# Zeroing the key stacks by halves on two engines, setting the values' ones later, and a new order of the steps

### What is the reference?

```python
def _L0_xattn_ref(value, key, query, mask, ...):        # value = key = ctx, query = x
    v, k, q = (t.reshape(B, -1, HEADS, HEAD_DIM) @ w for t, w in ...)
    scores = jnp.einsum('bqhd,bkhd->bhqk', q, k)
    scores = jnp.where(mask == 0, jnp.float32(-1e+20), scores)
    attn = jax.nn.softmax(scores / jnp.sqrt(jnp.float32(EMBED)), axis=-1)
    out = jnp.einsum('bhqk,bkhd->bqhd', attn, v).reshape(B, S, E)
    x = layernorm(out @ w_out + b_out + query, g1, beta1)
    ff = jax.nn.relu(x @ w_ff1 + b_ff1) @ w_ff2 + b_ff2
    return layernorm(ff + x, g2, beta2)

def _L1_xattn_ref(x, encoder_outputs, tgt_mask, ...):   # encoder_outputs = ctx
    h = _layernorm(x, ln1_g, ln1_b)
    x = x + _mha(h, h, h, ..., tgt_mask)
    h = _layernorm(x, ln2_g, ln2_b)
    x = x + _mha(h, encoder_outputs, encoder_outputs, ..., None)
    h = _layernorm(x, ln3_g, ln3_b)
    return x + jax.nn.relu(h @ ff_w1 + ff_b1) @ ff_w2 + ff_b2
```

### Which lines change?

- DVE and POOL each zero one half (2,048 elements per partition) of the key stack of lane 0, then of lane 1. Before, DVE zeroed all of lane 0's and POOL, after waiting for that, all of lane 1's. Waits on `k_zeroed` now want both halves.
- POOL no longer sets `v_ones` and the ones rows of lane 1's key stack ahead of its step loop: the ones of a lane's values are set at the head of its "v0", and lane 1's ones rows at the head of its "rows".
- DVE casts the identity (`ident_bf`) at the head of "mv" and no longer ahead of its steps.
- Four more dummy products stand behind the product of the head weights.
- The model of the scheduler: new earliest starts (lane 1's context and query later, "rows" and "skl" of lane 0 earlier), new costs of "mv", "v0" and "rows", a function `late` that makes steps wait for the low part of their operand, and a whole new table of priorities. With these the order of the steps changes on all engines over the whole kernel; lane 0's query bank is emptied ahead of lane 1's first keys.

```diff
--- before.py
+++ after.py
@@ -70,21 +70,21 @@
 PIECES = {"ff1": FF // PIECE, "qkv": 3 * FT * E // PIECE}
 SPLIT_OF = {n: f"qkv{n[1]}" for n in QKV}
 
-WARM_US, WARM_SHARE, WARM_MOST, WARM_FIRST = 0.22, 0.55, 40, 7
+WARM_US, WARM_SHARE, WARM_MOST, WARM_FIRST, WARM_NEXT = 0.22, 0.55, 40, 7, 4
 SIZES = {"dense": 2, "score": 4, "probs": 2, "turn": 2}
 
 
 COSTS = {
     "split": [("gpsimd", 1.3)], "load": [("gpsimd", 0.6), ("wire", 1.5), ("dma", 1.0), ("wire", 1.0)],
     "fold": [("tensor", 1.0), ("wire", 0.2), ("scalar", 0.6)], "turns": [("tensor", 0.25), ("wire", 0.2), ("scalar", 0.25)],
-    "mv": [("vector", 2.4)], "m1": [("tensor", 0.55), ("wire", 0.2), ("scalar", 0.6)],
+    "mv": [("vector", 2.7)], "m1": [("tensor", 0.55), ("wire", 0.2), ("scalar", 0.6)],
     "mk": [("vector", 1.2)], "fill": [("scalar", 1.95)],
     "ct": [("scalar", 0.63)], "cl": [("vector", 0.7)],
     "th": [("tensor", 0.5), ("wire", 0.2), ("scalar", 1.03)], "tc": [("vector", 0.52)], "tl": [("vector", 0.75)],
     "q": [("tensor", 1.45), ("wire", 0.2), ("scalar", 0.85)], "ql": [("vector", 0.9)],
     "k": [("tensor", 1.45), ("wire", 0.2), ("scalar", 0.85)], "kl": [("vector", 0.9)],
     "v": [("tensor", 1.45), ("wire", 0.2), ("vector", 0.8)],
-    "v0": [("gpsimd", 1.7)], "rx": [("gpsimd", 1.5)],
+    "v0": [("gpsimd", 2.3)], "rx": [("gpsimd", 1.5)],
     "max": [("tensor", 0.23), ("wire", 0.2), ("vector", 0.61)],
     "ng": [("vector", 0.45)],
     "nm": [("tensor", 0.33), ("wire", 0.2), ("scalar", 0.38)], "sn": [("sync", 0.62), ("wire", 2.1)],
@@ -102,8 +102,8 @@
 
 HELD = [(("ff1",), ("ff2",), TT), (("q",), ("sqh", "sql"), 2), (("k",), ("skh", "skl"), 2)]
 
-LANDS = {("ct", 0, 0): 5.3, ("q", 0, 0): 5.9, ("ct", 0, 1): 6.5, ("q", 0, 1): 6.5, ("mk", 0, 0): 5.8,
-         ("fill", 0, 1): 6.0, ("rows", 0, 0): 7.2, ("skl", 0, 0): 7.2}
+LANDS = {("ct", 0, 0): 5.7, ("q", 0, 0): 6.6, ("ct", 0, 1): 9.5, ("q", 0, 1): 9.5, ("mk", 0, 0): 5.8,
+         ("fill", 0, 1): 6.0, ("rows", 0, 0): 5.8, ("skl", 0, 0): 5.8, ("skh", 0, 0): 6.0}
 
 AFTER = {"ctx0": ("skh", 0, 0), "mask1": ("skh", 0, 0), "x0": ("sql", 0, 1), "rows0": ("sql", 0, 1),
          "w_out": ("sql", 0, 1), "ctx1": ("sql", 0, 1), "x1": ("sn", 0, 0, 1), "ff1_00": ("sn", 0, 0, 1),
@@ -112,57 +112,57 @@
          "rows2": ("split", "qkv1", 0, 5),
          "ff1_10": ("split", "qkv2", 0, 5), "ff1_11": ("split", "qkv2", 0, 5), "ff2_1": ("split", "ff1_11", 0, 3)}
 
-BONUS = {('cl', 0, 0): 55, ('cl', 0, 1): -660,
...
+BONUS = {('cl', 0, 0): 294, ('cl', 0, 1): 33,
...
 HOP = 0.1
 NM_AT = 3
 
@@ -176,7 +176,7 @@
     if kind == "load":
         return [("dma", LOAD_US.get(l, 1.4)) if engine == "dma" else (engine, us) for engine, us in COSTS["load"]]
     if kind == "rows" and l < 2:
-        return [("sync", 1.25), COSTS["rows"][1]] if l else [("gpsimd", 1.15), ("wire", 2.5)]
+        return [("sync", 1.25), COSTS["rows"][1]] if l else [("gpsimd", 2.45 if s else 1.15), ("wire", 2.5)]
     if kind in ("max", "exp") and l == 1:
         return [("tensor", 0.46), *COSTS[kind][1:]]
     if x[:2] == ("rs", 0):
@@ -267,6 +267,14 @@
     return [("ff2", 1, s, l)] if kind == "store" else []
 
 
+def late(x):
+
+    kind, l, s = x[:3]
+    if kind in ("q", "k") and l and (kind == "q" or l == 1):
+        return [(("tl", l, s), 0.45)]
+    return [(("tl", 3 * l, s), 0.45)] if kind == "ff1" and not x[3] else []
+
+
 def is_dense(x):
 
     return x[0] in ("turns", "fold", "m1", "q", "k", "v", "nm", "o", "th", "ff1", "ff2")
@@ -360,7 +368,9 @@
     def start(x):
         if any(y in pending for y in needed(x)):
             return None
-        ready = [done[y] for y in needed(x)] + [LANDS.get(x, 0.0)]
+        if any(y in pending for y, us in late(x)):
+            return None
+        ready = [done[y] for y in needed(x)] + [done[y] - us for y, us in late(x)] + [LANDS.get(x, 0.0)]
         for n, (first, last, count) in enumerate(HELD):
             if x[0] in first:
                 if owner.get(n, x[2]) != x[2]:
@@ -636,7 +646,7 @@
         q0_ready = sem("q0_ready")
         start_step = sem("start_step")
         ident_ready = sem("ident_ready")
-        ones_set = sem("ones_set")
+        ones_set = signal("ones_set", 1, kinds("v0"), "gpsimd")
         ones_row = sem("ones_row")
         warm_ready = sem("warm_ready")
         rows_ready = sem("rows_ready")
@@ -723,8 +733,10 @@
             if left:
                 eng.wait_ge(exp_full.sem, left)
             part = "hl".index(kind[2])
-            if l == 0:
-                eng.wait_ge((q_filled if kind[1] == "q" else k_zeroed)[s], 1)
+            if l == 0 and kind[1] == "q":
+                eng.wait_ge(q_filled[s], 1)
+            elif l == 0:
+                eng.wait_ge(k_zeroed[s], HALVES)
             if l == 0 and kind[1] == "k":
                 src, ready = ctxT[:, s], (ctx_hi, ctx_lo)[part]
                 made = ("cl" if part else "ct", 0, s)
@@ -745,7 +757,7 @@
 
         def set_ones(eng, s):
 
-            eng.wait_ge(k_zeroed[s], 1)
+            eng.wait_ge(k_zeroed[s], HALVES)
             for h in range(HALVES):
                 own = HROWS * h + R_ROWS + PARTS * R_MAX
                 eng.dma_start(k_stack[own:HROWS * h + HROWS:PARTS * LOW_ROW, s, h].bitcast(F32),
@@ -796,13 +808,9 @@
             @blk.gpsimd
             def _(pool):
 
+                for s in range(LANES):
+                    nc.gpsimd.memset(k_stack[:, s, 1].bitcast(F32), 0.0).then_inc(k_zeroed[s], 1)
                 nc.gpsimd.memset(minus_half[:], -0.5)
-                pool.wait_ge(k_zeroed[0], 1)
-                nc.gpsimd.memset(k_stack[:, 1].bitcast(F32), 0.0).then_inc(k_zeroed[1], 1)
-                nc.gpsimd.memset(v_ones[:], 1.0).then_inc(ones_set, 1)
-                pool.wait_ge(ones_set, 1)
-                pool.wait_ge(ones_row, 1)
-                set_ones(pool, 1)
                 row_at = {k: slice(RI[ROWS[k][0]], RI[ROWS[k][-1]] + 1) for k in BY_TOKEN}
                 loads = {**{k: (row[:, row_at[k]].rearrange("p r e -> p (r e)"), dram[k].partition_broadcast(P)) for k in BY_TOKEN},
                          **{n: (split_parts(n)[0], dram[n]) for n in SPLITS},
@@ -843,8 +851,11 @@
                     elif kind == "skl":
                         fill_stack(pool, step)
                     elif kind == "rows":
+                        if s:
+                            pool.wait_ge(ones_row, 1)
+                            set_ones(pool, s)
                         pool.wait_ge(rows_ready, 1)
-                        pool.wait_ge(k_zeroed[s], 1)
+                        pool.wait_ge(k_zeroed[s], HALVES)
                         for h in range(HALVES):
                             own = HROWS * h + R_ROWS + PARTS * R_MASK
                             pool.dma_start(k_stack[own:own + 1, s, h].bitcast(F32),
@@ -852,6 +863,8 @@
                                            ).then_inc(k_rows_set[s], 16)
                     elif kind == "v0":
 
+                        nc.gpsimd.memset(v_ones[:, s], 1.0).then_inc(ones_set.sem, 1)
+                        pool.wait_ge(ones_set.sem, ones_set.after(step))
                         wait_input("pool", pool, f"ctx{s}")
                         for t in range(TT):
                             last = nc.gpsimd.tensor_copy(v_ones[:, s, t, :, 0:HD],
@@ -986,14 +999,13 @@
                 nc.vector.memset(warm_in[:], 0.0).then_inc(warm_ready, 1)
 
                 nc.vector.memset(rows[:, ONES].bitcast(F32), 1.0).then_inc(ones_row, 1)
-                nc.vector.memset(k_stack[:, 0].bitcast(F32), 0.0).then_inc(k_zeroed[0], 1)
+                for s in range(LANES):
+                    nc.vector.memset(k_stack[:, s, 0].bitcast(F32), 0.0).then_inc(k_zeroed[s], 1)
 
                 dve.wait_ge(heads_product, 1)
                 nc.vector.tensor_scalar(q0_w[:], pv_ps[:, 0, 0, 0:P], E ** -0.5 / HD ** -0.5, None, ALU.mult
                                         ).then_inc(q0_ready, 1)
 
-                wait_input("dve", dve, "consts")
-                nc.vector.tensor_copy(ident_bf[:], ident).then_inc(ident_ready, 1)
                 for step in BY["vector"]:
                     kind, l, s = step[:3]
                     if is_dense(step):
@@ -1014,7 +1026,8 @@
                         nc.vector.tensor_scalar(rows[:, ZEROS], raw[:, 0:S], 0.0, None, ALU.mult).then_inc(rows_ready, 1)
                     elif kind == "mv":
 
-                        wait_input("dve", dve, "mask1")
+                        wait_input("dve", dve, "consts", "mask1")
+                        nc.vector.tensor_copy(ident_bf[:], ident).then_inc(ident_ready, 1)
                         dve.wait_ge(rows_ready, 2)
                         nc.vector.tensor_copy(mask1[:], mask1_raw.bitcast(U8)).then_inc(mask1_step, 1)
                         dve.wait_ge(mask1_step, 1)
@@ -1232,6 +1245,7 @@
                 wait_input("pe", pe, "consts")
                 nc.tensor.matmul(pv_ps[:, 0, 0, 0:P], wq_heads, wk_heads, start=True, stop=True
```

(22 more changed lines are left out.)

### Where does the old version spend its time?

One profiled execution on the slowest core, in us unless ns is written; L12 is line 12 of the kernel. 1 busy time (PEld: TensorE's weight loads), 2 busy tenths in 40 slices (PEclk: granted clock), 3 DMA queues, 4 the chain that ended last, 5 costly groups with the idle time before them and its releaser, 6 DMA issues.

```text
span 250.3 us, 3929 instructions; the slowest of 8 cores (244.2 to 250.3 us)
## 1 busy us (share of the span) xinstructions
PE 222.6 (89%) x1429; PEld 153.0 (61%) x1429; DVE 153.3 (61%) x324; ACT 89.4 (36%) x182; POOL 84.5 (34%) x138
## 2 busy tenths in 40 slices
PE   5385999988999979687989999989899999999995
PEld 2123466555687969334655757856467557788774
DVE  7914989946424853837758774678945995823101
ACT  5220173465441331111252544720276146540420
POOL 1981024798405990791492000400310002003000
PEclk9567999997999999959999999999999999999999
DMA  4573219650640005524434000330123000000001
GB/s 130 194 229 106 86 50 202 227 174 1 153 151 0 0 3 189 173 79 169 131 128 168 5 5 5 126 128 6 51 82 128 1 3 5 0 3 21 21 3 42
DMA packets 9362, 21.12 MB, mean 84 GB/s; under 512 B 1716, under 2 KB 2660, under 8 KB 9088
## 3 DMA queue, kind: packets, MB, share of 16 engines
q0 software_dynamic: 2896, 10.75, 14.3%
q1 hardware_dynamic: 4400, 6.70, 8.4%
q10 hardware_dynamic: 2048, 3.43, 4.0%
HBM read 10.45 MB, written 0.52 MB: 44 GB/s over the span
## 4 chain that ended last, share of the span: by engine, by line
PE 49%; DVE 19%; issue 16%; DMA 8%; POOL 5%; ACT 3%; ACTq 0%; DVEq 0%; POOLq 0%; SPq 0%
PE dense_ps L1161 11%; PE dense_ps L1347 10%; DVE m_tok L1066 8%; PE score_ps L1207 7%; PE pv_ps L1368 6%; PE score_ps L1193 5%; PE score_ps L1202 4%; DMA q_stack<-nmT 4%; DMA k_stack<-ctxT 3%; PE dense_ps L1328 2%; POOL k_stack L801 1%; DVE k_stack L989 1%; DMA q_stack<-qT 1%; DVE st L1120 1%; POOL rstd L871 1%
## 5 line engine op out<-in xcount | busy, mean ns | idle before, releaser
L1066 DVE TENSOR_REDUCE m_tok<-score_ps 128x2 f32<-128x512 f32 x96 | 59.0, 684 | 20.3 <-PE score_ps L1202 20.2
L980 ACT ACTIVATE probs<-score_ps 128x512 f32<-128x512 f32 x96 | 49.7, 603 | 39.8 <-PE score_ps L1207 39.5
L1202 PE MATMUL score_ps<-k_stack,q_stack 128*128 128x512 f32 x96 | 44.4, 537 | 4.5 <-DMA k_stack<-ctxT 3.5
L1207 PE MATMUL score_ps<-q_stack,k_stack 128*128 128x256 f32 x192 | 40.6, 336 | 2.7 <-DMA q_stack<-nmT 2.5
L871 POOL TENSOR_TENSOR rstd<-vare,minus_half 128x2 f32<-128x2 f32 x10 | 7.5, 752 | 95.4 <-DVE vare L1129 95.4
L1207 PEld LDWEIGHTS score_ps<-q_stack,k_stack 128*128 128x128 f32 x192 | 30.8, 197 | 9.7 <-DMA q_stack<-nmT 3.2
L1214 PE MATMUL dense_ps<-warm_in 128*128 128x512 bf16 x82 | 29.4, 458 | 5.7 <-DVE qT L1038 4.3
L1113 DVE TENSOR_TENSOR y<-dense_ps,res 128x256 f32<-128x256 f32 x20 | 8.5, 425 | 41.2 <-PE dense_ps L1328 20.0
L1347 PE MATMUL dense_ps<-ff_w,hid 128*128 128x256 f32 x128 | 28.5, 380 | 0.4 <-ACT hid L968 0.4
L1202 PEld LDWEIGHTS score_ps<-k_stack,q_stack 128*128 128x128 f32 x96 | 19.4, 207 | 13.9 <-DVE m_tok L1066 6.5
L1347 PEld LDWEIGHTS dense_ps<-ff_w,hid 128*128 128x128 f32 x128 | 24.1, 190 | 4.0 <-issue 0.8
(11 more groups left out here) (99 smaller groups left out, 274.0 us busy)
## 6 DMA issues: line engine op xcount, KB each, us to landing
q_stack<-qT ACTq DMA_DIRECT2D x12, 256.0 KB, 2.5
ff_w<-in_ff POOLq DMA_DIRECT2D x4, 512.0 KB, 6.7
ff_w<-in_ff POOLq DMA_DIRECT2D x2, 1024.0 KB, 6.3
k_stack<-kT SPq DMA_DIRECT2D x16, 128.0 KB, 2.2
q_stack<-qT SPq DMA_DIRECT2D x6, 256.0 KB, 2.8
ff_w<-in_qkv POOLq DMA_DIRECT2D x2, 768.0 KB, 6.1
k_stack<-ctxT SPq DMA_DIRECT2D x8, 128.0 KB, 4.0
row<-in_rows POOLq DMA_DIRECT2D x2, 512.0 KB, 6.0
```

The lines of the kernel that those rows point to most:

```text
L980: nc.scalar.activation(probs[:, use % 2, 2 * kt + k::4], score_ps[:, BANK[step]], ACT.Exp, scale=HD ** -0.5).then_inc(probs_ready.sem, 1)
L1066: nc.vector.tensor_reduce(m_tok[:, s, hs, t, j::HSLOTS], score_ps[:, BANK[step]], AX.X, ALU.max).then_inc(max_taken.sem, 1)
L1202: return nc.tensor.matmul(bank_, q_stack[:, s, slot, P * t:P * t + P], k_stack[:, s, :, slot], start=(l != 1), stop=True)
L1207: mm = nc.tensor.matmul(bank_[:, h], k_stack[:, s, h, slot, P * kt:P * kt + P], q_stack[:, s, slot], start=(l != 1), stop=(l != 1 or h == 1))
```

### How fast was the old version?

| what | value |
|---|---|
| time, three runs | 250.02 us median (249.13 to 251.79) |
| the profiled execution's own time | 251.85 us |
| its span, slowest core (core 0) | 250.3 us |
| spans of the eight cores | 244.2 to 250.3 us |
| granted clock, core 0 / the other cores | 0.951 / 0.971 to 0.979 |
| PE busy | 222.6 us (89%), of it 29.4 us dummy products |
| DVE busy | 153.3 us (61%) |
| ACT, POOL busy | 89.4 us (36%), 84.5 us (34%) |
| PE busy in 0 to 21 us, and granted clock there | 10.55 us, 0.75 |
| PE busy in 21 to 50 us | 27.65 of 29 us |

### Did it help?

Slower: a run takes 0.63% more time than it did.

| | time (median) | ratio to the kernel before, 95% interval |
|---|---|---|
| before | 250.56 us (20 runs) | |
| after | 252.16 us (20 runs, 250.53 to 254.35) | 1.0063 (1.004 to 1.0087) |

The kernel became 1.6 us slower, where 3.8 us less was forecast. The profiled execution took 251.22 us, the span of its slowest core (core 5) was 249.6 us, and the eight cores lay between 245.9 and 249.6 us.

A forecast was written before the change was run, and what follows sets the result against it. The prediction took TensorE to bound the kernel behind the start, and the wait for lane 0's stacks ahead of that. Three quarters of a 5 us gain came off: 250.0 - 0.75 x 5 = 246.2 us, range 242.5 to 250.3.

The forecast's parts named there:

- Lane 0's stacks come about 5 us earlier: At the start: less serial zeroing and POOL ones work ahead of lane 0's stacks; first scores at 16 to 17 us.
- Zeroing by halves might not overlap: Start, DVE and POOL zeroing: without overlap the four halves take the same 7 us; low keys gain 3 us, otherwise 5.
- The last landing ahead of the first scores shrinks by 1 to 2 us: Start, landing of the keys' low part (6.68 us): 1 to 2 us shorter, as lane 1's competing high keys come later.
- Three quarters of the 5 us reach the end: Whole kernel: 0.75 x 5 us of the start's gain reaches the end; new waits and clock dips take the rest.
- The way to the other side: Rival: zeroing delays DVE's query work, start gains only 1 us; middle adds 3 us TensorE waits; 252 us, no separate chance.
- The slowest core is chosen by dips of its clock: Whole kernel: clock dips (0.951 on core 0) help choose the slowest core, one reason for counting only three quarters; no separate size.

### Why was the prediction wrong?

**The main cause.** The start became faster by what was forecast, and the new order of the steps, which came with it, put two pieces of POOL's work into places where they hold up the way to the end. With the old order and the new start the kernel took 247.1 us, with the new order and the old start 256.9 us, against 250.06 us for neither: the order alone costs 6.9 us. Moving two weight loads of POOL (512 KB each) from 2 us ahead of the query stack of attention 1 (the DMAs that stack lane 0's queries, for which its first score product waits) to behind it brought 4.2 us of this back; holding POOL's residual sums until DVE was through with the mask of attention 1 (a chain of seven short instructions) brought 3.7 us; both together 7.5 us, to 245.02 us and a ratio of 0.976. Nothing of the measured loss is then left, and the new order is then better than the old one under the same start (a ratio of 0.976 against 0.988).

**Point by point.**

- *Lane 0's stacks come about 5 us earlier.* Right: the first score product started at 15.8 us against 20.5 us, medians of the cores, and at 16.16 us on the slowest core, 16 to 17 us having been named.
- *Zeroing by halves might not overlap, as a cast had stretched to 3.57 us beside POOL's memset.* It overlapped: 1.76 us for each half on DVE, with POOL's beside it at the same rate. The hindrance is real, but it met the wrong instructions in this reasoning: it was seen on a cast, and the change runs memsets side by side.
- *The last landing ahead of the first scores shrinks by 1 to 2 us, as lane 1's keys come later.* Half right: it took 5.83 us after 6.68 us and is now that of the queries; lane 0's low keys were issued at 9.60 us and no longer end the wait; lane 1's high keys were issued at 12.86 us, hardly other than before (13.53), but then lane 0's stacks were nearly through.
- *Three quarters of the 5 us reach the end, the rest goes to other waits of the new order.* This is the step that failed. It gave the new order a price of a quarter of the gain, 1.25 us, without looking at what it moves; the order measured 6.9 us by itself, and the start's own gain under the old order reached the end in full (2.8 us at the first score product, 3.0 us at the end). The new order lets POOL run far ahead (the weights of attention 2 were split at 90.7 us against 109.0 us, medians), and with it everything that POOL starts.
- *The way to the other side: both engines at once hold up DVE, so the start gains 1 us only, and the reordered middle leaves TensorE waits worth 3 us.* The time named there was 252 us, and the kernel took 252.16 us; that the two meet so closely is luck. The first half was wrong: DVE was not held up in the start, which gained what was hoped, but by POOL at 34 to 40 us. The second half was right in kind: TensorE waited 3.7 to 6.0 us for the query stack of attention 1, against at most 2.0 us before.
- *The slowest core is chosen by dips of its clock.* Hardly here: the two slowest cores (249.6 and 249.3 us) were the two whose mask chain was held up longest (6.6 and 6.3 us, 2.5 to 5.0 us on the others), and their granted clocks were 0.964 and 0.973, the second the highest of the eight. With the last feed-forward's loads cut to a quarter of their bytes, too, the two cores with a chain of 2.5 us had the two shortest spans. This rests on two executions.

**First collision: weights ahead of queries (4.2 us).** In the kernel before, POOL splits the weights of attention 2 until 109.0 us and issues the loads of the last feed-forward right behind (medians), behind the query stack of lane 0, which landed in 3.4 us there (core 5, 90 to 110 us):

```profile
q_stack<-qT ACTq DMA_DIRECT2D x2, 256.0 KB, 3.4
```

After, POOL is 18 us ahead, and issues 1 MB at 90.5 to 93.3 us; the query stack, issued 2 us later, lands after 7.2 us on core 5, and TensorE waits 4.9 us for it (3.7 to 6.0 us over the cores). With the loads moved behind it the stack landed in 2.4 us, and the wait was 0.6 or 0.7 us. That it is the bytes was shown by leaving three quarters of them out with the order of all instructions kept: the stack then landed in 3.1 us, the wait was 0.6 to 1.2 us, and the kernel took 246.73 us. The Trainium skill, page "DMA: Bandwidth & Descriptors", section "Queues, rings and completion order", says that a DMA engine takes turns among the queues that have work for it, a packet at a time; by that, a load on one queue slows a stack on another even with different issuing engines, and these traces agree (the load came from POOL's queue, the stack from ACT's and SP's).

**Second collision: POOL's element work beside DVE's mask (3.7 us).** In the kernel before, POOL's first sums of the residual started at 43.32 us, and DVE's mask was done at 35.4 us. After, both fall on 34 to 40 us, and single instructions of DVE stand until POOL pauses: a cast of 128x512 took 3.54 us and not 0.43 us on one core, a scaling of 128x2 elements 2.70 us and not 0.17 us on another. On core 5 the chain of waits runs through DVE alone from 31.0 to 40.4 us, as the maxima of the scores stand behind the mask. The Trainium skill, page "SBUF — State Buffer", section "Who interferes with whom", names casts, copies and tensor_scalar as the operations of VectorE that can contend with GpSimd for a shared pair of ports, and says that tensor_reduce never does, nor an instruction with at most one SBUF input outside the two-port modes; the traces agree: the reduction in the chain kept its 0.67 to 0.68 us beside POOL's work, and DVE's memsets of the start took 1.76 us beside POOL's. The page says that whichever issues first gets the shared pair for the whole of its instruction and that the other fully blocks; here the cast of 3.54 us (34.55 to 38.09 us) stood through four of POOL's instructions in a row, so the measured wait was longer than one of them.

The metric makes this dearer than a mean would tell. Which instruction is caught, and whether one is, differs from core to core (2.5 to 6.6 us in one execution), and the time is that of the slowest of eight. With only the weight loads moved the chain took 6.3 to 6.7 us on all eight, in the one execution looked at, and the kernel still gained 4.2 us; so the two delays are separate.

**What stays open.** How the 4.2 us of the first collision divide between the wait itself and the lower clock that was granted around it (0.66 to 0.91 from 95 to 105 us on the eight cores, against 1.00 on all of them once the loads were moved). It also stays open why the new start is worth 5.3 us in the new order and 3.0 us in the old one; the first score product accounts for 1 us of the difference.

### What carries over to other kernels?

When a change comes with a new order of the steps, price the two apart: the order was worth more than the edit here (6.9 us against 3.0 to 5.3 us). An engine off the critical path that gets ahead is not harmless: ask for each of its transfers which stack it will run into, and gate a load that is needed 100 us later behind the transfers that are needed now. Keep POOL's element work away from a serial chain of casts and scalings on DVE; reductions and memsets of DVE, which were not slowed beside it here, can stand there instead.

### What did the runs show of the hardware that was not expected?

- A DVE instruction, small or large, can stand through several of POOL's instructions in a row: 2.70 us for 128x2 elements (0.17 us alone), 3.54 us for a cast of 128x512 (0.43 us alone), and 4.68 us for the same cast on a core of the kernel with the old start and the new order. It differs from core to core in the same execution.
- Memsets on DVE and POOL at once did not slow each other: 1.76 us on DVE for 128x2048, and 3.55 us for two on POOL, against 3.47 and 3.51 us for 128x4096 each with no memset beside it.
- A stack of 256 KB from SBUF to SBUF lands in 2.4 us with no such load ahead of it, and in 7.2 us behind 1 MB of weights from HBM.
